# Cross-attention: a new order of the steps of a unit, shared by all engines

### Which function is being tuned?

```
def mha(xq, ctx, wq, wk, wv, wo, bo):
    q = (xq @ wq).reshape(b, sq, H, DH).transpose(0, 2, 1, 3)
    k = (ctx @ wk).reshape(b, sk, H, DH).transpose(0, 2, 1, 3)
    v = (ctx @ wv).reshape(b, sk, H, DH).transpose(0, 2, 1, 3)
    scores = jnp.einsum('bhqd,bhkd->bhqk', q, k) / math.sqrt(DH)
    attn = jax.nn.softmax(scores, axis=-1)
    out = jnp.einsum('bhqk,bhkd->bhqd', attn, v)
    return out.transpose(0, 2, 1, 3).reshape(b, sq, INNER) @ wo + bo

h1 = adaln(x, t, norm1_w, norm1_b)
x = mha(h1, h1, ...) + x            # self-attention, 1024 keys
h2 = adaln(x, t, norm2_w, norm2_b)
x = mha(h2, context, ...) + x       # cross-attention, 77 keys
h3 = adaln(x, t, norm3_w, norm3_b)
x = glu_ff(h3, ff_w1, ff_b1, ff_w2, ff_b2) + x
# around it: x = x + block(layernorm(x)); then a quantised feed-forward in the same way
```

### What does the change do?

`cross_slots`, which put items into five slots of a unit that `unit` then wove into scores, rests and values, gives way to a fixed list `CROSS_UNIT` of a unit's steps; a number behind a step's name says which unit it works for (-1: the one before, 1: the next, 2: the one after it). For `scores` the number is the chunk, where 4 is chunk 0 of the next unit. `program` gives every engine the list in the order of its places plus a lag; `LAGS` is empty, so all have the same order. SyncE keeps going through `STEPS`.

```diff
-def cross_slots(m):
-    return [[(-1, ("out", 0)), (1, m[0][0]), (1, m[0][1])],
-            [(-1, ("out", 1)), (1, m[1][0]), (1, m[1][1]), (2, ("q", 0))],
-            [(1, ("row", 0)), (1, ("row", 1)), (2, ("q", 1))],
-            [(2, ("k", 0)), (1, ("v", 0))],
-            []]
+CROSS_UNIT = (
+    ("normT", -1, 0), ("split", 0), ("out", -1, 0), ("out", -1, 1), ("max", 1, 0, 0), ("rest", 0),
+    ("norm", -1, 1), ("max", 1, 0, 1), ("scores", 1), ("scores", 2), ("q", 2, 0), ("lo", -1, 0),
+    ("normT", -1, 1), ("split", 2), ("hi", -1, 0), ("rest", 1), ("max", 1, 1, 0), ("hi", -1, 1), ("lo", -1, 1),
+    ("q", 2, 1), ("values", 0), ("rest", 2), ("max", 1, 1, 1), ("proj", 0), ("row", 1, 0), ("k", 2, 0),
+    ("scores", 3), ("values", 1), ("rest", 3), ("proj", 1), ("v", 1, 0), ("row", 1, 1), ("values", 2),
+    ("norm", 0, 0), ("scores", 4), ("values", 3))
+LAGS = {}
...
-        else:
-            if g // 4 % 2:
-                if c in (2, 3):
-                    self.proj(1, g // 8, 0, tile + c - 2)
...
+    def cross_unit(self, a, g, first_max):
+        for kind, *at in CROSS_UNIT:
+            if kind in ("norm", "normT", "hi", "lo"):
+                v = g + at[0]
+                if v >= 0 and v // 4 % 2 == 0:
+                    self.norm(kind, (NT + TPB if v < 8 else 2 * NT) + 2 * (v % 4) + at[1])
+            elif kind == "proj":
+                ai, b, half = (1, g // 8, 0) if g // 4 % 2 else (0, 1, 1) if g < 8 else (1, 0, 1)
+                self.proj(ai, b, half, 2 * (g % 4) + at[0])
+            elif kind == "split":
+                if (g, at[0]) in CROSS_SPLITS:
+                    self.add("split", c=CROSS_SPLITS[g, at[0]])
+            elif kind in ("scores", "rest", "values"):
+                v, c = g + at[0] // a.chunks, at[0] % a.chunks
+                if 0 <= v < UNITS:
+                    self.add(kind, 1, v, c=c)
+            elif 0 <= g + at[0] < UNITS:
+                self.add("item", 1, g + at[0], first_max[at[1]][at[2]] if kind == "max" else (kind, at[1]))
...
         for g in range(UNITS):
-            self.unit(x, g, cross_slots(n))
+            self.cross_unit(x, g, n)
...
+    def program(self, engine):
+        lags = LAGS.get(engine, {})
+        at = self.cross_at
+        def place(i):
+            st = self.steps[i]
+            kind = st.what[0] if st.kind == "item" else st.kind
+            return i + (lags.get(kind, 0) if i >= at else 0)
+        return [self.steps[i] for i in sorted(range(len(self.steps)), key=place)]
...
+    PROGRAM = {engine: schedule.program(engine) for engine in ("PE", "ACT", "POOL", "DVE")}
...
-            for st in STEPS:
+            for st in PROGRAM["PE"]:
                 piece(st)
```

More of the change, by code:

```diff
@@ L299, in attention @@
         self.add("scores", 1, 0, c=0)
+        self.cross_at = len(self.steps)
         self.outer_banks = (2, 3)
         for g in range(UNITS):
-            self.unit(x, g, cross_slots(n))
+            self.cross_unit(x, g, n)
+        for c in range(x.chunks):
+            if not any(s.kind == "values" and (s.ai, s.g, s.c) == (1, UNITS - 1, c) for s in self.steps):
+                self.add("values", 1, UNITS - 1, c=c)
         if LATE_OUT:
@@ L1126, in _ @@
                     act.sem_inc(semaphore, CREDIT)
-            for st in STEPS:
+            for st in PROGRAM["ACT"]:
                 piece(st)
@@ L1412, in piece @@
                     setup(st.what)
-            for st in STEPS:
+            for st in PROGRAM["POOL"]:
                 piece(st)
@@ L1677, in _ @@
                     dve.sem_inc(semaphore, CREDIT)
-            for st in STEPS:
+            for st in PROGRAM["DVE"]:
                 piece(st)
```

### What does the profiler show before the change?

How to read it: one execution, slowest core, us unless ns; L and a number is a source line. 1 busy time by engine, 2 the same in 40 slices (tenths; PEclk the granted TensorE clock), 3 DMA queues, 4 the chain that set the end, 5 groups by cost and what they waited for, 6 DMA issues and landing times.

```text
span 1337.1 us, 30602 instructions
## 1 busy us (share of the span) xinstructions
PE 1148.7 (86%) x12732; PEld 740.2 (55%) x12739; DVE 897.2 (67%) x1754; ACT 593.1 (44%) x855; POOL 640.5 (48%) x572
## 2 busy tenths in 40 slices
PE   4789999999999999999899989777777788989966
PEld 1355666566566556556566656544544555555644
DVE  5668866766676677677576685665556567675675
ACT  3345454544444444444444554333333353255655
POOL 5546765655555565665555553444234345501220
PEclk7799999999999999999999999998999989889988
DMA  7320122022112202202202221214222250000000
GB/s 257 103 56 11 39 49 49 2 49 49 26 25 49 49 2 49 49 2 49 49 2 49 49 65 39 56 38 114 61 54 42 56 166 31 0 1 17 16 1 32
DMA packets 41854, 63.52 MB, mean 48 GB/s; under 512 B 11459, under 2 KB 22383, under 8 KB 41461
## 3 DMA queue, kind: packets, MB, share of 16 engines
q1 hardware_dynamic: 40413, 60.91, 18.1%
q10 hardware_dynamic: 1304, 0.66, 0.2%
HBM read 20.63 MB, written 2.10 MB: 17 GB/s over the span
## 4 chain that ended last, share of the span: by engine, by line
PE 52%; DVE 17%; DMA 8%; issue 7%; ACT 6%; POOL 5%; SPq 3%; ACTq 1%; DVEq 0%
PE outs L742 8%; PE mixed L763 6%; PE scores L801 5%; PE scores L802 5%; DMA head_operands<-qk_pairs 4%; PE outs L824 4%; PE outs L826 3%; SPq L609 3%; PE outs L825 3%; DVE maxes L1606 3%; PE outs L876 3%; PE outs L719 3%; PE scores L860 3%; POOL exps_rest L1395 2%; PE outs L752 2%
## 5 line engine op out<-in xcount | busy, mean ns | idle before, releaser
L1395 POOL TENSOR_TENSOR exps_rest<-exps 128x1024 f16<-128x1024 f32 (+1 forms) x267 | 464.8, 1746 | 352.3 <-ACT exps L1105 351.4
L1105 ACT ACTIVATE exps<-scores 128x1024 f32<-128x1024 f32 (+1 forms) x320 | 297.8, 936 | 248.9 <-PE scores L802 248.9
L1606 DVE TENSOR_REDUCE maxes<-mixed 128x1 f32<-128x512 f32 x512 | 336.1, 684 | 61.7 <-PE mixed L763 59.1
L824 PE MATMUL outs<-values,exps 128*128 128x65 f16 (+1 forms) x2176 | 229.1, 193 | 7.3 <-POOL exps_rest L1395 6.8
L825 PE MATMUL outs<-values,exps 128*128 128x64 f16 (+1 forms) x2176 | 228.9, 192 | 0.0
L826 PE MATMUL outs<-values,exps_rest 128*128 128x65 f16 (+1 forms) x2176 | 228.7, 195 | 0.0
L801 PE MATMUL scores<-head_operands 128*128 128x512 f16 (+1 forms) x576 | 220.1, 382 | 7.8 <-DMA head_operands<-neg_max_rows 7.3
L824 PEld LDWEIGHTS outs<-values,exps 128*128 128x128 bf16 (+1 forms) x2176 | 202.0, 98 | 34.3 <-POOL exps_rest L1395 11.1
L802 PE MATMUL scores<-head_operands 128*128 128x512 f16 (+1 forms) x576 | 219.8, 382 | 0.0
L825 PEld LDWEIGHTS outs<-values,exps 128*128 128x128 bf16 (+1 forms) x2176 | 201.1, 98 | 24.0 <-issue 0.3
L763 PE MATMUL mixed<-head_operands 128*128 128x512 f16 x512 | 181.0, 389 | 26.2 <-DMA head_operands<-qk_pairs 11.6
(11 more groups left out here) (200 smaller groups left out, 1669.0 us busy)
## 6 DMA issues: line engine op xcount, KB each, us to landing
head_operands<-qk_pairs SPq DMA_DIRECT2D x128, 256.0 KB, 4.1
head_operands<-qk_pairs SPq DMA_DIRECT2D x32, 128.0 KB, 2.4
stage<-in_L_xcond_ff_w_dram SPq DMA_DIRECT2D x3, 1024.0 KB, 5.0
residual<-in_x_dram SPq DMA_DIRECT2D x4, 512.0 KB, 9.9
stage<-in_L_ffn_w_dram SPq DMA_DIRECT2D x2, 1024.0 KB, 5.2
head_operands<-in_x_dram SPq DMA_DIRECT2D x1, 2048.0 KB, 12.5
out_dram<-out_tile SPq DMA_DIRECT2D x16, 128.0 KB, 1.7
attn_outT<-in_L_xcond_attn_wq_dram SPq DMA_DIRECT2D x1, 1024.0 KB, 8.4
```

Of the source, the lines that this page charges most:

```text
L824: mm(o, eb[:, sl], vb[:, DH:VW], start=(kt == 0 and q == 0), stop=False, skip_group_check=True)
L1105: A(E[0:a.ks, c % RING, 0:n], SP_[c % 2][0:a.ks, 0:n], ACT.Exp, scale=SCALE).then_inc(s.exps, 1)
L1395: G.tensor_tensor(R[0:a.ks, c % RING, 0:n], e, e.bitcast(BF16).rearrange("p (n two) -> p n two", two=2)[:, :, 1], ALU.subtract).then_inc(s ...
L1606: V.tensor_reduce(mx[:, h, t, kh:kh + 1], m[:, :], AX_X, ALU.max).then_inc(s.maxed, 1)
```

### How fast was the old version?

| | |
|---|---|
| median of 3 runs | 1346.85 us (1343.43 to 1349.99) |
| profiled execution, its own time | 1338.89 us |
| span of the profile | 1337.1 us |
| mean granted clock of TensorE | 0.959 |
| PE busy | 1148.7 us (86%) |
| DVE busy | 897.2 us (67%) |
| POOL busy | 640.5 us (48%) |
| ACT busy | 593.1 us (44%) |

### What was expected?

The prediction took the cross-attention chain to hang mostly on TensorE, waiting for order rather than throughput. Of 55.2 us of waits 45 go and 14 come back, net 31: 1347 - 31 = 1316 us, range 1297 to 1340.

### What happened to the run time?

Change in run time: -4.1%.

The changed kernel takes 1292.63 us (median of 4 runs, 1290.9 to 1294.87) against 1348.42 us of the kernel before (4 runs, 1343.43 to 1350.76): a ratio of 0.9592, 95% interval 0.9558 to 0.9626, so 4.1% faster. The profiled executions lie 47.5 us apart (1338.89 and 1291.37 us), the medians 55.8 us: the profiled execution of the kernel before is faster than all its others.

What follows compares the result with a forecast made beforehand.

Steps and rivals of the forecast that it cites:

- four waits of TensorE: Cross-attention, 835 to 1085 us: restack 18.8, normalised tile's transpose 16.9, k behind q's eviction 9.8, row transposes 9.7; 55.2 us.
- 14 us of new waits: Cross-attention: given back for the second output transpose close behind values and division, and VectorE's and GpSimd's in-order queues showing more.
- The chain of the stage mostly hangs on TensorE: Cross-attention: TensorE is the engine on which the chain mostly hangs; every other engine is busy less.
- TensorE isn't full and waits for order, not for throughput; the gain lies in the stage alone: Cross-attention: TensorE busy 14.74 us of 20 us; no work removed or added; nothing expected before or behind the stage.
- 45 of the 55.2 us of four waits go: Cross-attention, sixteen units: the new order removes 45 of the 55.2 us that TensorE spends in four waits.
- three users of two banks in a row: Two small PSUM banks: this makes the tile's transpose wait 16.9 us for the maxima's evictions; the new list alternates other work.
- Most of the 18.8 us for the restack goes: Between k and maxima: an estimated 6 us of TensorE's work would cover the 5.3 us path of the queries' and keys' restack.
- q's early place: Unit's first half: q moves there, giving k distance from q's eviction, a wait of 9.8 us.
- Idle time was the only thing counted: Cross-attention: the forecast counted only TensorE's waits removed and added, and said the change removes no work and adds none.
- The baseline: Whole kernel: the 31 us net gain was taken from 1347 us, giving 1316 us.
- The other side, GpSimd and VectorE holding up each unit by 4 us more,: Cross-attention: in-order queues cost TensorE 4 us a unit beyond removed waits; about 1356 us; slower by over 0.5% had 0.10.

### Why it came out faster than predicted

The main cause: two of the four moves, q in the first half of the unit (with k behind it) and the maxima taken apart from the tile transposes and rows, opened two loops that set the units. A unit with layer norms fell from 17.78 to 13.05 us: its chain had run through the in-order queues of GpSimd, VectorE and ScalarE. A plain one fell from 14.35 to 12.51 us: its chain had run from the restack's DMAs through the maxima, q's eviction and k to the next restack.

With these two moves alone, and the outputs and the chunks' scores, rests and values in their old places, the kernel took 1298.2 us, 0.9653 of the time before; the whole change has 0.9592. With the maxima, tile transposes and rows put back into their old sequence the kernel took 1331.4 us (0.9918): the units with layer norms went back to 17.5 us, the plain ones only to 13.3. With q and k put back late it took 1324.2 us (0.9878): the plain ones went back to 14.3 us, the others to 15.3. The two returns, 2.9% and 3.3%, are together more than the 4.1% gained, so neither move's worth is separate. Two things stay open. The late q and k brought a wait of a projection (16.9 us) that the kernel before didn't have, so that return is no clean measure of the move; and the projections and the layer norms' `hi` and `lo` moved as well and were not put back by themselves. Which pieces of the first loop hold it in single steps, GpSimd's low half of the tile or VectorE's evictions, was not taken apart further.

The step of the prediction that failed is its sum. It took four waits of TensorE for the whole cost, expected 14 us of new waits, and put TensorE's busy time at nothing without a reason. It had 45 - 14 = 31 us; the profiles show 41.3 us of the four waits gone, 4.7 us of others come, and 11.2 us less of busy time, 47.8 us in the stage.

Point by point:

- *The chain of the stage mostly hangs on TensorE.* Wrong. Of the 250 us of chain from 835 to 1085 us 52.6 us lay on TensorE, 49.1 on VectorE, and the rest on ScalarE, GpSimd, DMAs and issuing. So a sum of TensorE's waits was no measure of what set the units.
- *TensorE isn't full and waits for order, not for throughput; the gain lies in the stage alone.* Right. Its matmuls stayed the same, its idle time in the stage fell from 65.3 to 28.6 us, and the start of the feed-forward part moved by 48.4 us, the span's end by 47.5 us.
- *45 of the 55.2 us of four waits go.* Nearly right: they fell to 8.0 us (restack), 5.5 us (tile transposes, now for another releaser), 0.4 us (rows) and none (k), so 41.3 us went. That three users of two banks in a row held up the tile transposes was right: with their old sequence put back these wait 9.0 us for the maxima again.
- *Most of the 18.8 us for the restack goes, since six us of work stand between k and the maxima.* 10.8 us went. The way from k to the maxima grew from 5.3 to 6.8 us in the units shown, and the wait stayed the largest. Its weight was overrated: k moved back by itself doubled the wait to 16.0 us and lengthened the stage by 6.4 us only, and with the outputs and chunks put back the wait was 17.6 us while 40.2 of the 47.8 us of the stage stayed gained. q's early place, which had half a sentence, weighed more: moving q back as well as k cost 22.4 us on top of the 6.4, part of it by the projection that then waits for q's bank.
- *14 us are given back to new waits.* This term was mis-sized. PE's other waits in the stage were 8.4 us before and 13.1 us after, so 4.7 us came back, and waits for GpSimd's rests, which were to show more often, fell from 7.3 to 1.2 us. VectorE's and GpSimd's queues did not hold up TensorE more in shorter units.
- *Idle time was the only thing counted.* This is the largest term that was wrong. TensorE's busy time in the stage fell by 11.2 us with the same matmuls. By the granted clock, 0.96 over 271.4 us and 0.98 over 223.6 us with levels of 1.2 and 2.4 GHz, some 22 and 9 us ran at the lower one, so about 6 us of the 11 are the clock's by this estimate (the clock is given to two places, so it can be off by some 2 us). The rest fits matmuls whose ends no longer stand free before a wait: a score matmul lasts 0.38 us in the rows, while the next starts 0.22 us behind it; this was not tested apart, and the ends of matmuls in a trace are modelled. The Trainium skill, page "TensorE: Matmul & The Clock Gate", section "Step-by-step: what each phase is for", says that a matmul in a stream hides its drain behind the next one and a single one can't; the two numbers fit this, but with a modelled end they don't prove it.
- *The baseline.* The prediction set 31 us of gain, read from the profile, against a median; the medians moved by 55.8 us, the profiled executions by 47.5, so 8.3 us of the miss is which execution the profile had caught. Timed again beside other runs, the kernel before had medians of 1342.12 and 1344.45 us, against which the gain would be 49.5 and 51.8 us.
- *The other side, GpSimd and VectorE holding up each unit by 4 us more,* did not happen; both kinds of unit are shorter. Its 1356 us comes out of 4 us a unit in all (64 us less the 55.2 us of waits), not of 4 us more than the waits give, which would be some 1411 us.

### What carries over to other kernels?

Where several engines go through one list of steps, look in the chain for pieces that come back at a fixed distance: that distance is a loop, and what one engine waits for is only its shadow, so estimate a reorder by the loop, with all engines in it, and not by the sum of one engine's waits. Look at each kind of unit by itself: here two kinds hung on two loops. Put each eviction well ahead of the next user of its bank, and users of the same banks apart from each other. When the waits of a tuned TensorE fall, expect its busy time to fall too (here by 11.2 us, some 6 of them by the clock as estimated from the granted clocks).

### What did the runs show of the hardware?

Short waits in a row stood ahead of a fall of the clock here, which cost time beyond their own length. With the maxima, tile transposes and rows bunched again, four waits of 0.24 to 1.15 us within some 4 us were followed by score matmuls 0.43 us apart instead of 0.22, and the stage's clock was 0.93 against 0.98, though TensorE was idle for less (48.5 us) than in the kernel before (65.3 us at 0.96). So the sum of the idle time alone doesn't tell the clock; that its place does fits these rows, but was not tested. 18.6 of the 38.5 us that this order cost were busy time. The Trainium skill, page "TensorE: Matmul & The Clock Gate", section "A second HAM failure mode: psum-queue depth-cycling", describes such a case, in which frequent short idling between groups of matmuls makes the clock swing between its two levels; the granted clock here agrees, at 1.00, 0.66 and 1.00 in the three stretches of 5 us from 1005 to 1020 us.

The repeating wait of the tile transposes for the maxima's evictions went away with no more banks than before. The Trainium skill, page "Perfetto Trace Analysis", section "Optimization Strategy", reads a gap that repeats as a possible lack of SBUF or PSUM for the next tile; here the order of the two banks' users was enough: the wait fell from 16.9 to 5.5 us, for another releaser, and with the old sequence of these users put back 9.0 us of waits for the maxima came back.
